# Two neighbouring tiles of the token stage from three products instead of four

**Profiler page.** The page is one execution under the profiler, slowest core; times in us unless marked ns, Lnnn a source line. Parts: engine busy times, 40 slices in busy tenths (PEclk is TensorE's granted clock), DMA queues, the critical chain, the costliest instruction groups (busy, mean ns, idle before and its releaser), DMA issues.

```text
span 1116.9 us, 24157 instructions
## 1 busy us (share of the span) xinstructions
PE 984.6 (88%) x6992; PEld 850.8 (76%) x6993; DVE 632.2 (57%) x1681; ACT 505.4 (45%) x1261; POOL 517.2 (46%) x1034
## 2 busy tenths in 40 slices
PE   7989999999998799589988888888479999999960
PEld 5788898898895566278877677767369999999950
DVE  7477576476444888856776676766522222222216
ACT  1233234234203354535766676666335555555524
POOL 2577577478521333422455555555534444444430
PEclk9989999999998899799999999999589999999985
DMA  9566663553100500113600000000211111111119
GB/s 368 213 232 239 229 239 114 228 232 119 44 8 7 113 13 1 31 23 113 263 17 16 16 16 16 16 16 20 64 30 42 42 41 40 39 42 42 42 27 271
DMA packets 41556, 102.89 MB, mean 92 GB/s; under 512 B 7158, under 2 KB 28512, under 8 KB 38693
## 3 DMA queue, kind: packets, MB, share of 16 engines
q1 hardware_dynamic: 29941, 88.67, 23.0%
q0 software_dynamic: 5760, 9.68, 2.5%
q10 hardware_dynamic: 5808, 3.96, 1.1%
HBM read 86.11 MB, written 18.32 MB: 93 GB/s over the span
## 4 chain that ended last, share of the span: by engine, by line
PE 40%; issue 38%; POOLq 10%; DMA 4%; SPq 3%; POOL 2%; ACT 2%; DVE 2%; DVEq 0%; ACTq 0%
PE pe L1651 17%; POOLq L563 6%; PE pe L1660 4%; PE pe L183 2%; PE pe L184 2%; SPq L1025 2%; DMA x<-yy_d 2%; POOLq L553 2%; PE pp L212 1%; DMA raw<-in_xw 1%; PE pp L1569 1%; POOL xdum L556 1%; PE pp L1633 1%; PE pp L1635 1%; PE pp L1637 1%
## 5 line engine op out<-in xcount | busy, mean ns | idle before, releaser
L1651 PE MATMUL pe<-wm,xm 128*128 128x193 f32 x1008 | 174.0, 331 | 0.4 <-issue 0.4
L1651 PEld LDWEIGHTS pe<-wm,xm 128*128 128x128 f32 x1008 | 168.0, 192 | 5.1 <-issue 5.1
L861 ACT ACTIVATE hT<-pe,eb 128x128 f32<-128x128 f32 x336 | 100.2, 382 | 129.1 <-PE pe L990 129.1
L1003 PE MATMUL pp<-w2s,hT 128*128 x672 | 120.5, 329 | 0.7 <-issue 0.2
L1003 PEld LDWEIGHTS pp<-w2s,hT 128*128 128x128 f32 x672 | 107.8, 190 | 5.2 <-issue 4.7
L916 PE MATMUL pp<-xT,wqk 128*96 128x128 f32 x512 | 72.1, 301 | 32.1 <-issue 20.7
L916 PEld LDWEIGHTS pp<-xT,wqk 128*96 128x96 f32 x512 | 65.1, 181 | 36.5 <-issue 24.4
L765 DVE TENSOR_TENSOR ys<-pp,b2s 128x192 f32<-128x192 f32 x56 | 20.0, 358 | 123.1 <-PE pp L1003 120.5
L987 PE MATMUL pe<-xsT,ew 128*128 128x128 f32 x672 | 85.6, 278 | 2.3 <-ACT xsT L849 2.3
L987 PEld LDWEIGHTS pe<-xsT,ew 128*128 128x128 f32 x672 | 83.4, 194 | 2.9 <-ACT xsT L849 2.9
L559 POOL DMA_INDIRECT yy_d<-ys,yix x56 | 57.4, 1024 | 46.4 <-issue 46.4
(11 more groups left out here) (268 smaller groups left out, 2239.9 us busy)
## 6 DMA issues: line engine op xcount, KB each, us to landing
xm<-in_xm SPq DMA_DIRECT2D x7, 2688.0 KB, 13.8
raw<-in_xwa SPq DMA_DIRECT2D x7, 1792.0 KB, 7.8
raw<-in_xwb SPq DMA_DIRECT2D x7, 1536.0 KB, 11.1
x<-in_x SPq DMA_DIRECT2D x4, 1536.0 KB, 8.3
xs<-xs_d SPq DMA_DIRECT2D x56, 96.5 KB
x<-yy_d SPq DMA_DIRECT2D x8, 672.0 KB
w1s<-in_W SPq DMA_DIRECT2D x1, 4608.0 KB, 15.2
w2s<-in_W SPq DMA_DIRECT2D x1, 4608.0 KB, 25.4
```

What stands on the lines that cost most here:

```text
L861: last = f(self.hT[:, u, c], pe1[:, 2 * u + c % 2, (c // 2) * ROWS:(c // 2 + 1) * ROWS], ACT.Gelu, bias=self.b1[:, u, c:c + 1])
L1003: last = mm(pp[:, u, 0:D], self.hT[:, u, n], self.w2s[:, bass.ds(e, 1), n * D:(n + 1) * D].rearrange("p o d -> p (o d)"), start=(n == 0), ...
L1651: mm(y[:, 0:D + 1], cell(q, c), wm[:, q, c], start=(q + c == 0), stop=(q == 3 and c == KC - 1))
```

**Starting point.**

| | value |
|---|---|
| median of 3 runs | 1117.38 us (1117.28 to 1119.68) |
| profiled execution | 1119.08 us, span 1116.9 us |
| granted TensorE clock, mean | 0.939 |
| TensorE busy | 984.6 us (88%) |
| VectorE busy | 632.2 us (57%) |
| ScalarE busy | 505.4 us (45%) |
| GpSimd busy | 517.2 us (46%) |
| L1651 matmul, main products of the tiles | 1008 instructions, 174.0 us busy |
| L1651's share of the chain that ended last | 17% |

**Computes.**

```python
def _L0_tok_ref(x, ln1_g, ln1_b, w1, b1, ln2_g, ln2_b, w2, b2):
    # B, C, H, W = 64, 3, 224, 224; P = 16; SHIFT = 8; DIM = 192
    # x comes as (64, 3, 112, 112)
    out5 = _patch_shift(x, SHIFT)              # x and its four diagonal shifts by 8
    waves = _haar_detail_mean(out5)            # (3a - b - c - d) / 6 of each 2 x 2
    tok = _layernorm(_patchify(out5, P), ln1_g, ln1_b) @ w1 + b1         # 3840 -> 192
    wtok = _layernorm(_patchify(waves, P // 2), ln2_g, ln2_b) @ w2 + b2  # 960 -> 192
    return tok + wtok
...
h = _L0_tok_ref(x, ...)
h = h + _L0_attn_ref(_layernorm(h, axis=-1), ...)
h = h + _L0_ffn_ref(_layernorm(h, axis=-1), ...)
```

**Change tried.** For two neighbouring tiles of a token row, left cells L, right cells R = the next tile's left cells, and that tile's right cells N, the old kernel computes L Wl + R Wr and R Wl + N Wr, four products of 6 chunks for each of the two cell rows. The new one computes M = R (Wr - Wl) once, then (L + R) Wl + M and (R + N) Wr - M. For this the tiles of a row hold tokens 0 and 2, 1 and 3, 4 and 5 instead of 0 and 1, 2 and 3, 4 and 5, and the cells and wavelet inputs lie in another order. L + R overwrites L in the loaded input; R + N goes into a new buffer `sm`. M lies in `pp`, and VectorE adds it to both tiles. Six pairs use this form: all rows but the first, which stays as it was. The weight differences `wd` are made once. To make room, `sqs`, `wsq` and `rs` have one buffer instead of two, and `xh` three instead of four. Stores and transposed writes of a non-adjacent tile are split in two.

```diff
 UNIT_AT = [(1, 2, 16), (2, 1, 16), (3, 0, 32)]
+CELLS = (0, 2, 4, 5, 6, 1, 3)
+TOKENS = (0, 2, 4, 5, 1, 3)
+AT_CELL = ((0, 5), (5, 1), (2, 3))
+AT_TOKEN = (0, 2, 1)
+FIRST_J = (0, 1, 4)
+STEP_J = (2, 2, 1)
+STEPS = (2, 2, 1, 7, 2, 2, 1)
+XH_AT = (0, 1, 0, 1, 0, 1, 2)
...
-        sqs = sb("sqs", [P, 2, 2, NA], to=e1)
+        sqs = sb("sqs", [P, 2, NA], to=e1)
         sq6 = sb("sq6", [P, 4, P], to=e1)
-        xh = sb("xh", [P, 4, D], to=e1)
+        xh = sb("xh", [P, 3, D], to=e1)
         bs = sb("bs", [P, 4, D], to=e1)
         st1 = sb("st1", [P, 4, 16], to=e1)
-        rs = sb("rs", [P, 2, NB], to=e1)
+        rs = sb("rs", [P, NB], to=e1)
...
+        sm = sb("sm", [P, 2, KC, P], to=e1)
+        wv = sb("wv", [P, 2, 2 * NA + 2 * NB], to=e1)
+        sqt = sb("sqt", [P, (KC - 1) * NA], to=e1)
+        wd = sb("wd", [P, 2, KC, D + 1], to=e1)
...
-            i, j = (0, pos) if pos < 3 else (1, pos - 4)
-            return i, 2 * j, 14 * r + 7 * i + 2 * j, 1
+            i, kind = pos // 4, pos % 4
+            return i, kind, 14 * r + 7 * i + FIRST_J[kind], STEP_J[kind]
+
+        def is_shared(tile):
+
+            return tile[1] % 4 < 2 and (not isinstance(tile[0], int) or tile[0] > 0 or tile[1] >= 4)
+
+        def group(tile):
+
+            return 2 * tile[0] - 1 if tile[1] < 4 else 2 * tile[0]
...
-            def stats(idx, b):
+            def stats(idx):
 
                 act.wait_ge(stat_mm, idx + 1)
-                nc.scalar.activation(rs[0:STAT, b], pp[0:STAT, 0, 0:NB], ACT.Copy)
-                nc.scalar.activation(rs[B:B + STAT, b], pp[0:STAT, 0, B:NA], ACT.Copy).then_inc(stat_out, 1)
+                for row, lo, hi, src in ((0, 0, 2 * P, 0), (0, 2 * P, 3 * P, 5), (B, 0, P, 5), (B, P, 2 * P, 3), (B, 2 * P, 3 * P, 1)):
+                    last = nc.scalar.activation(rs[row:row + STAT, lo:hi], pp[0:STAT, 0, src * B:src * B + hi - lo], ACT.Copy)
+                last.then_inc(stat_out, 1)
 
...
+            def weights_apart():
+
+                for a in range(2):
+                    v.tensor_tensor(wd[:, a], wm[:, 2 * a + 1], wm[:, 2 * a], ALU.subtract).then_inc(wd_set, 1)
+
+            def cell_sums(b, loads, u, done):
+
+                dve.wait_ge(x_ld[b], loads)
+                dve.wait_ge(sq_half, 2 * u + 2)
+                dve.wait_ge(tok_mm, done)
+                x = xm[:, b].rearrange("p a c n -> p (a c) n")
+                odd = x[:, :, 5 * B:7 * B]
+                v.tensor_tensor(sm[:].rearrange("p a c n -> p (a c) n"), odd, x[:, :, B:3 * B], ALU.add)
+                dve.drain()
+                v.tensor_tensor(x[:, :, 0:2 * B], x[:, :, 0:2 * B], odd, ALU.add).then_inc(sm_set, 1)
...
+                    if not (isinstance(r, int) and r == 3) and pos in (3, 6):
+                        if isinstance(r, int) and (r, pos) == (0, 3):
+                            weights_apart()
+                        if pos == 3:
+                            cell_sums(1, 16 * r + 16, 3 * r + 2, 7 * r + 2)
+                        else:
+                            cell_sums(0, 16 * r + 32, 3 * r + 3, 7 * r + 6)
...
-                    older = back(t2[0], t2[1], (3, 3, 3, 7, 4, 4, 4)[t2[1]])
+                    older, x = back(t2[0], t2[1], (3, 3, 2, 2, 2, 2, 7)[t2[1]]), xh[:, XH_AT[t2[1]]]
                     if older:
                         dve.wait_ge(xh_T, number(older) + 1)
-                    v.tensor_scalar(xh[:, k2], h2, s2[:, 8:9], s2[:, 10:11], ALU.subtract, ALU.mult)
+                    v.tensor_scalar(x, h2, s2[:, 8:9], s2[:, 10:11], ALU.subtract, ALU.mult)
                 dve.drain()
                 if t1:
-                    stored = 32 * t1[0] + (16 if t1[1] >= 4 else 0)
+                    each = 32 if STEPS[t1[1]] > 1 else 16
+                    stored = (1 if t1[1] == 3 else 2) * each * t1[0] + (each if t1[1] >= 4 else 0)
                     if not (isinstance(stored, int) and stored == 0):
                         dve.wait_ge(bs_st[k1], stored)
                     v.scalar_tensor_tensor(h1, s1b[:], s1[:, 6:7], cb[:], ALU.mult, ALU.add)
                 if t2:
-                    v.tensor_tensor(h2, h2, xh[:, k2], ALU.add).then_inc(bs_set, 1)
+                    v.tensor_tensor(h2, h2, x, ALU.add).then_inc(bs_set, 1)
                 if t1:
                     dve.drain()
                     v.scalar_tensor_tensor(h1, s2b[:], s1[:, 7:8], h1, ALU.mult, ALU.add)
+                    minus = is_shared(t1) and t1[1] % 4 == 1
+                    if is_shared(t1):
+                        dve.drain()
+                        last = v.scalar_tensor_tensor(h1, pp[:, 1, 0:D], s1[:, 4:5], h1, ALU.mult, ALU.subtract if minus else ALU.add)
+                        if minus:
+                            last.then_inc(m2_free, 1)
                 if t0:
                     dve.wait_ge(tok_mm, number(t0) + 1)
                     v.tensor_tensor(m, stat, const[:, C_INV:C_INV + 4].rearrange("p (a c) -> p a c", a=2), ALU.mult)
+                    if is_shared(t0):
+                        dve.drain()
+                        v.scalar_tensor_tensor(st[:, 0:1], pp[:, 1, D:D + 1], (1 - 2 * (t0[1] % 4)) / PATCH, st[:, 0:1], ALU.mult, ALU.add)
...
-                    v.scalar_tensor_tensor(h1, y1[:, 0:D], s1[:, 4:5], h1, ALU.mult, ALU.add)
+                    v.scalar_tensor_tensor(h1, y1[:, 0:D], s1[:, 4:5], h1, ALU.mult, ALU.subtract if minus else ALU.add)
...
-                    n0 = (j0 + q % 2) * B
+                    n0 = AT_CELL[kind][q % 2] * B
                     return xm[:, b, q // 2, c, n0:n0 + P]
...
+                    if shared is not None:
+                        if kind == 0:
+                            pe.wait_ge(wd_set, 2)
+                            pe.wait_ge(sm_set, shared + 1)
+                            if not isinstance(shared, int) or shared > 0:
+                                pe.wait_ge(m2_free, shared)
+                            for a in range(2):
+                                for c in range(KC):
+                                    mm(pp[:, 1, 0:D + 1], xm[:, b, a, c, 5 * B:7 * B], wd[:, a, c], start=(a + c == 0), stop=(a == 1 and c == KC - 1))
+                            unit_stats()
+                        for a in range(2):
+                            for c in range(KC):
+                                x = xm[:, b, a, c, 0:2 * B] if kind == 0 else sm[:, a, c]
+                                mm(y[:, 0:D + 1], x, wm[:, 2 * a + kind, c], start=(a + c == 0), stop=(a == 1 and c == KC - 1))
+                    for q in range(0 if shared is not None else 4):
                         if first:
...
-    g["xm"] = np.ascontiguousarray(rows[:, :, :, :7]).reshape(NC, P, KC * NA)
+    g["xm"] = np.ascontiguousarray(rows[:, :, :, CELLS]).reshape(NC, P, KC * NA)
...
```

More of the change, by code:

```diff
@@ L357, in sync @@
         for n in range(4):
-            sp.wait_ge(bs_st[n], 112)
+            sp.wait_ge(bs_st[n], (224, 224, 112, 112)[n])
         for dst, src in ((self.mowT[:], self.A["mowT"]), (self.mowR[:], self.A["mowR"]), (self.owT[0:H2], self.A["owT"]), (self.owT[H2:H2 + 1, 1, :], self.A["ob"])):
@@ L1123, in build @@
         inb = raw[0:1, 13 * D:16 * D]
-        wsq = sb("wsq", [P, 2, 2 * NA + 2 * NB], to=e1)
+        wsq = sb("wsq", [P, 2 * NA + 2 * NB], to=e1)
         x6 = sb("x6", [P, 4, KC, P], to=e1)
-        wv = sb("wv", [P, 2, 2 * NA + 2 * NB], to=e1)
         wv6 = sb("wv6", [P, 6 * P], to=e1)
         wsq6 = sb("wsq6", [P, 6 * P], to=e1)
-        sqt = sb("sqt", [P, KC * NA], to=e1)
+        sm = sb("sm", [P, 2, KC, P], to=e1)
+        wv = sb("wv", [P, 2, 2 * NA + 2 * NB], to=e1)
+        sqt = sb("sqt", [P, (KC - 1) * NA], to=e1)
+        wd = sb("wd", [P, 2, KC, D + 1], to=e1)
         e1.close()
@@ L1151, in build @@
         bs_st = [sem(f"bs_st{n}") for n in range(4)]
+        wd_set, sm_set, m2_free = sem("wd_set"), sem("sm_set"), sem("m2_free")
         NTOK = 25
@@ L1265, in _, with squares @@
         def _(act):
-            def squares(u, b, loads, a):
+            def squares(u, b, loads, a, used=None):
                 act.wait_ge(x_ld[b], loads)
                 act.wait_ge(sq_free, 2 * u + a + 1)
+                if used is not None:
+                    act.wait_ge(stat_mm, used)
                 src = xm[:, b, a].rearrange("p c n -> p (c n)") if b < 2 else x6[:, 2 * a:2 * a + 2].rearrange("p q c n -> p (q c n)")
+                if b < 2:
+                    nc.scalar.activation(sqs[:, a], src[:, 0:NA], ACT.Square)
+                    src = src[:, NA:KC * NA]
                 nc.scalar.activation(sqt[:, 0:src.shape[1]], src, ACT.Square).then_inc(sq_half, 1)
@@ L1275, in squares @@
                         act.wait_ge(sum_mm, 1)
-                    nc.scalar.activation(wsq[:, b] if b < 2 else wsq6[:], wv[:, 1 - b] if b < 2 else wv6[:], ACT.Square).then_inc(wsq_set, 1)
+                    nc.scalar.activation(wsq[:] if b < 2 else wsq6[:], wv[:, 1 - b] if b < 2 else wv6[:], ACT.Square).then_inc(wsq_set, 1)
             def store(tile):
```

(47 more changed lines are left out.)

**Forecast.** The prediction took TensorE to bound the token stage: 24.1 us saved, less 12 for late round openings and 2 for weight differences and clock, gives 10.1 us gained, so 1,107 us, range 1,096 to 1,115.

**After the run.** Slower: a run takes 1.6% more time than it did.

The kernel became slower. In eight runs each the change took 1135.63 us (1134.19 to 1137.72) and the kernel before 1117.66 us (1116.01 to 1119.95); the ratio is 1.0159, with a 95% interval of 1.0145 to 1.0173. The profiled execution's span grew from 1116.9 to 1133.3 us.

What follows compares the result with a forecast made beforehand.

Steps and rivals of the forecast that it cites:

- TensorE bounds the stage, and 144 instructions at 0.1675 us save 24.1 us: Token stage: TensorE runs without a gap; dropping 24 instructions from each of six pairs saves 24.1 us.
- VectorE's added work is nearly balanced: Token stage, per round: VectorE gets 9.1 us more work against 6.0 us of waiting left, part of it absorbed.
- The price for a VectorE slowed by GpSimd (0.42 us becoming 0.89): VectorE steps while GpSimd works: 0.42 us becomes 0.89, the basis for 5 us stalls of TensorE at all pairs.
- Three pauses of about 4 us where a round opens, 12 us: Pairs opening a round: the shared product waits for sums and buffer release, VectorE about 4 us late, 12 us given back.
- partly absorbed in the wait for GpSimd's roots: VectorE's sums run while it would wait for GpSimd's roots anyway, 19.1 us in ten waits, 1.9 each.
- The pairs in the middle of a round gain in full: Mid-round pairs have the long last-column tile ahead of them, so they should keep their full saving.
- Weight differences and the clock, about 2 us: Token stage: making the weight differences once and a clock dip after stalls cost about 2 us together.
- The way to the other side that the prediction named: All six pairs: slowed VectorE stalls TensorE 5 us each, 30 against 24.1, making 1,123 us; chance of slower 0.06.

**Why the prediction was wrong.**

The prediction said 1,107 us, 10 us faster, and gave 0.06 to slower; measured were 1135.6 us, 18 us slower. The main cause: TensorE paused 29.1 us in all around the shared products, where the kernel before never paused, and ran the products behind the pauses at a lowered clock, 10.6 us more. The largest part, 16.1 us of pauses and 7.4 us of slower products, fell at the three pairs that open a round, where TensorE waits ahead of work that it could have done first. With 4.4 us of statistics moved ahead of these waits there, and nothing else changed, the ratio to the kernel before fell from 1.0159 to 0.9987.

- **TensorE bounds the stage, and 144 instructions at 0.1675 us save 24.1 us.** Right. The second tile of each pair needs 4.10 us where it needed 8.04 us. With the sharing taken out and the new order kept, the ratio was 0.998, so the rest of the change costs nothing by itself.
- **VectorE's added work is nearly balanced.** Right in its sizes: a sum took 1.76 us for the estimated 1.9, one more read of the shared product 0.42 us. The amount didn't decide: with all of that work kept, but TensorE's waits covered and the sums put behind the release, the kernel took 1110.3 us, 0.9934 of before. The price for a VectorE slowed by GpSimd (0.42 us becoming 0.89) set two different steps side by side; but one step, L1507, did take from 0.42 to 1.30 us in the trace before.
- **Three pauses of about 4 us where a round opens, 12 us.** Right in place and mechanism, too small in size: 5.64, 5.14 and 5.35 us, together 16.1. Sums cut from 1,536 to 128 elements left pauses of 2.6 to 2.8 us, so about half is the sums with the GpSimd steps they hold up, and half the way to the release. I had counted the sums as partly absorbed in the wait for GpSimd's roots; they delayed the roots instead, and the wait came on top (1.98 us). The trace shows two of GpSimd's steps at 1.76 and 2.04 us beside the sums.
- **The pairs in the middle of a round gain in full.** This step failed. The first pair paused 9.0 us: VectorE began the weight differences only at 82.35 us, when TensorE had been ready since 79.7, and these (2.6 us) and the sums (3.5 us) came one after the other. With the sums not waited for, 6.1 us stayed. The later two paused 1.6 and 2.4 us, for ScalarE's transposed writes, the sums and, once, GpSimd's squares. Together the three gave back 13.0 us of pauses where the prediction had nothing.
- **Weight differences and the clock, about 2 us.** This is the term that was mis-sized most. The first 24 instructions of the six pairs took 38.5 us instead of 27.8, 10.6 us. At the three openings of a round the granted clock in this stretch was 0.58, 0.71 and 0.60 behind pauses of 5.1 to 5.6 us, a mix of the 2.4 and 1.2 GHz levels, and the products took 7.11, 5.78 and 6.79 us. With the statistics ahead of the waits the pauses there were 0.7 to 1.2 us, the clock 1.00 and the products 4.2 us. In a kernel without sharing, with waits put in, 2.2 to 2.3 us at these places also left 1.00 and 4.2 us. In the middle of a round the pauses are only part of it: two of those three places had 5.65 and 5.78 us before the change too, without a pause. By the Trainium skill, page "TensorE: Matmul & The Clock Gate", Part 1, the array runs at half rate by default and recent activity releases it. The trace agrees where TensorE paused long: no shared product behind a pause of over 5 us ran at the full clock.

Forecast given back: 12 + 2 = 14 us. Measured: 29.1 + 10.6 + 2.4 = 42 us against 24.1. The way to the other side that the prediction named, pauses of 5 us at all six pairs, was near in its sum of pauses (30 against 29.1 us) and left the clock out.

**What to carry to other kernels.**

When one engine prepares input for the engine that bounds the stage, put the wait ahead of the first instruction that really reads the input, and put work that needs neither input nor buffer ahead of the wait: 4.4 us of such work at three places was worth 19 us here. A shared intermediate in a single buffer adds a release to the path of the bounding engine, and work that stands ahead of the release in the releasing engine's stream lengthens the pause; look at order as well as at totals. Price a pause of TensorE at its length plus the slower products behind it. Don't count the average slack of another engine as a cover for new work until the steps of that engine have been laid out in time around the wait. Two ways were not tried: weight differences made earlier, and a second buffer for the shared product.

**What the runs showed of the hardware that was not expected.**

- Two f32 sums of 1.76 us on VectorE held up GpSimd: its one-column steps beside them took 1.76 and 2.04 us, against 0.19 and 0.92 us in the kernel before, and 0.30 and 0.57 us beside sums cut to 128 elements. By the Trainium skill, page "SBUF — State Buffer", section "SBUF: two separate sides", VectorE and GpSimd share a pair of ports as an exclusive lock for a whole instruction when the VectorE operation has two SBUF inputs and the GpSimd operation reads SBUF. The trace agrees with it: the two steps end about when the two sums end, and 1.76 us is just the length of one sum.
- Behind pauses of nearly the same length the clock was not always the same: with the sums cut to 128 elements a pause of 2.73 us left 4.20 us for 24 instructions, and one of 2.64 us left 5.88 us. What decides between them stays open.
- In the kernel before, without any pause, the first products behind the one-column statistics of the last-column tile took 5.65 and 5.78 us in two of three places (granted clock 0.72 and 0.70) and 4.10 us in the third. So the clock also fell where the trace shows no idle time of TensorE; what lowers it there stays open.
